# GNN layer and routed experts on one core: fill-up writes moved to SyncE, expert-tile pieces moved within the last pair's layers, seven unread products added

### Which function is being tuned?

```python
# N = 6250 nodes (padded to 6272), 206250 edges sorted by destination, all float32
xn = layernorm(x)
agg = segment_sum(xn[src] * edge_weight[:, None], dst) + epsilon * xn
h = relu(layer_norm(agg @ w1.T + b1, g1, beta1))     # 256 -> 512
h = relu(layer_norm(h @ w2.T + b2, g2, beta2))       # 512 -> 256
x = x + h
xt = layernorm(x)
probs = softmax(xt @ Wr + br)                        # 8 experts
top_p, top_idx = top_k(probs, 2)
weights = top_p / top_p.sum()
xe = layernorm(xt) * ln_g[e] + ln_b[e]
y[e] = gelu(xe @ W1[e] + b1[e]) @ W2[e] + b2[e]      # 256 -> 1024 -> 256
out = x + sum over the 2 chosen experts of weight * y[expert]
```

### Which lines change?

Five things differ. The eight writes of `pad` rows behind the ends of the queues are issued by SyncE, one at each of eight offsets from 40.2 to 44.4, and no longer by ScalarE at offset 37. Tile 83 is turned and has the first half of its up before the last pair's first item; its second half, its gelus, down and out are moved too. Tile 84 keeps its ups near their place, and its two gelus, down and out move back. VectorE loads the two offsets for the last window's sum 6 steps before the end of the edges and not 3. Tile 85 and the tail keep their offsets. Seven 128x512 products, which nothing reads, are added to TensorE's order at five offsets.

```diff
--- before.py
+++ after.py
@@ -26,6 +26,7 @@
 FIRST_MOE = 92
 LATE_MOE = 62
 AMONG = 36
+WARM = ((10.9, 2), (14.9, 1), (25.9, 2), (28.9, 1), (33.9, 1))
 MOE_EVERY = 14
 TAIL_EVERY = 6
 MAYBE = 4
@@ -37,8 +38,8 @@
 Spots = namedtuple("Spots", "turn scale up0 gelu0 up1 gelu1 down0 down1 out add")
 EVEN = Spots(0, 1, 3, 5, 5, 7, 8, 11, 13, 27)
 TAIL = Spots(0, 1, 3, 5, 4.5, 6.5, 11, 12.5, 14, 15)
-BETWEEN = (Spots(1, 1.5, 6, 8.5, 12.5, 13.5, 18.2, 18.4, 26.5, 27.5),
-           Spots(12.7, 14, 18.6, 20.5, 18.8, 22.5, 29.2, 29.4, 33, 34),
+BETWEEN = (Spots(-3, -2.5, -0.5, -0.3, 6, 9, 12.2, 18.2, 24.5, 25.5),
+           Spots(12.1, 13.3, 18.4, 27.2, 18.6, 31.2, 29.2, 34, 36.2, 37),
            Spots(26.5, 27.5, 29.6, 31.5, 35.5, 36.2, 37, 38.5, 40.5, 41.5))
 
 
@@ -353,6 +354,12 @@
                     for i in range(2):
                         sp.dma_start(stage[i][2 * P:3 * P, :], pad[:, :]).then_inc(s_tail_clear, 16)
                     sp.dma_start(queue[E * CAP:E * CAP + P, :], pad[:, :]).then_inc(s_pad_rows, 16)
+                if q == NQ - 1:
+                    for e in range(E):
+                        yield at + 40.2 + 0.6 * e
+                        sp.wait_ge(s_ends, 1)
+                        n = sp.value_load(ends[0:1, e:e + 1], min_val=0, max_val=E * CAP)
+                        sp.dma_start(queue[bass.ds(n, P), :], pad[:, :]).then_inc(s_pad_rows, 16)
                 if q < NS:
                     for i in range(m):
                         yield at + 42 + 2 * i
@@ -486,12 +493,6 @@
                         for b in range(2):
                             ins = nc.scalar.copy(rows[:, i, 1, b, :], node[b][:, 0:ROW])
                         ins.then_inc(s_copied, 1)
-                if q == NQ - 1:
-                    yield at + 37
-                    act.wait_ge(s_ends, 1)
-                    for e in range(E):
-                        n = act.value_load(ends[0:1, e:e + 1], min_val=0, max_val=E * CAP)
-                        act.dma_start(queue[bass.ds(n, P), :], pad[:, :]).then_inc(s_pad_rows, 16)
 
             def scale_rows(j):
                 act.wait_ge(s_xt, j + 1)
@@ -739,6 +740,13 @@
                 if part == 1:
                     ins.then_inc(s_f2, 1)
 
+            def keep_warm():
+                for offset, n in WARM:
+                    yield plan.beat[-1] + offset
+                    pe.wait_ge(s_window, W)
+                    for _ in range(n):
+                        nc.tensor.matmul(window[0][:, :], ident, w1_sb[:, 0:HID], start=True, stop=True)
+
             def tile_work(j):
                 at = plan.spots[j]
                 yield at.turn
@@ -756,7 +764,7 @@
                 yield at.down1
                 down(j, 1, e)
 
-            weave([pair(q) for q in range(NQ)] + [tile_work(j) for j in range(plan.SURE)], step, ET)
+            weave([pair(q) for q in range(NQ)] + [tile_work(j) for j in range(plan.SURE)] + [keep_warm()], step, ET)
             for j in range(plan.SURE, SLOTS):
                 more = pe.alloc_register(f"more_pe{j}")
                 pe.reg_mov(more, j)
@@ -887,7 +895,7 @@
 
             def window_sums():
                 for i in range(W):
-                    yield edge_steps(i) - 3
+                    yield edge_steps(i) - (3 if i < W - 1 else 6)
                     lo = dve.value_load(cols[0:1, i:i + 1], min_val=0, max_val=(AGG - 1) * D)
                     hi = dve.value_load(cols[0:1, W + i:W + i + 1], min_val=0, max_val=(AGG - 1) * D)
                     yield edge_steps(i) + (1 if i < W - 1 else -0.5)
```

### What does the profiler show before the change?

How to read it: one execution, slowest core, us unless ns; L and a number is a source line. 1 busy time by engine, 2 the same in 40 slices (tenths; PEclk the granted TensorE clock), 3 DMA queues, 4 the chain that set the end, 5 groups by cost and what they waited for, 6 DMA issues and landing times.

```text
span 2465.0 us, 40920 instructions
## 1 busy us (share of the span) xinstructions
PE 2030.5 (82%) x9926; PEld 1614.8 (66%) x9926; DVE 1299.3 (53%) x4835; ACT 652.1 (26%) x1579; POOL 1715.8 (70%) x1728
## 2 busy tenths in 40 slices
PE   0677768788888898888798888898888998888797
PEld 0344436477777677676577677777777777776686
DVE  6355465465557456546456556555646555555311
ACT  4101002022223232222123232322423322223342
POOL 0777777777777777777777777777777777774121
PEclk9788888798999999999899999999999999898899
DMA  9954545666766766766666766777675766765463
GB/s 311 308 163 131 157 144 169 174 189 183 218 202 194 211 199 190 207 187 203 179 197 195 215 194 192 224 216 196 196 230 162 237 184 194 203 194 168 135 200 90
DMA packets 225484, 476.88 MB, mean 193 GB/s; under 512 B 42336, under 2 KB 140256, under 8 KB 219488
## 3 DMA queue, kind: packets, MB, share of 16 engines
q0 software_dynamic: 92592, 225.96, 34.6%
q1 hardware_dynamic: 131504, 247.16, 30.7%
q10 hardware_dynamic: 1152, 1.07, 0.1%
HBM read 426.62 MB, written 95.33 MB: 212 GB/s over the span
## 4 chain that ended last, share of the span: by engine, by line
PE 32%; POOL 18%; DMA 12%; issue 8%; DVE 5%; SPq 1%; ACT 1%; ACTq 1%; DVEq 0%; POOLq 0%
POOL gathered L562 16%; DMA gathered<-normed_nodes,src_sb 11%; PE window L631 9%; PE up L727 8%; PE down_bank L738 8%; PE node L655 2%; POOL out L587 2%; PE node L673 1%; DVE select L867 1%; DVE n_stats L917 1%; PE node L707 1%; PE node L687 1%; PE node L665 0%; DMA sorted_rows<-rows 0%; DMA out<-y_sb,goes_to 0%
## 5 line engine op out<-in xcount | busy, mean ns | idle before, releaser
L562 POOL DMA_INDIRECT gathered<-normed_nodes,src_sb x1612 | 1542.8, 957 | 544.3 <-issue 503.4
L631 PE MATMUL window<-gathered,select 128*128 128x256 f32 x3224 | 993.7, 425 | 288.6 <-DMA gathered<-normed_nodes,src_sb 252.7
L867 DVE TENSOR_SCALAR select<-const,rel_sb,wgt_sb 128x128 f32<-128x128 f32 x1612 | 546.8, 365 | 871.5 <-PE window L631 825.5
L631 PEld LDWEIGHTS window<-gathered,select 128*128 128x128 f32 x3224 | 603.8, 208 | 540.1 <-issue 303.1
L727 PEld LDWEIGHTS up<-xt,w_now 128*128 128x128 f32 x3296 | 424.7, 206 | 62.0 <-ACT xt L503 52.6
L727 PE MATMUL up<-xt,w_now 128*128 128x128 f32 x3296 | 436.6, 291 | 30.9 <-ACT xt L503 30.6
L738 PE MATMUL down_bank<-w_all,hid_t 128*128 x1648 | 401.5, 388 | 9.1 <-ACT hid_t L514 5.3
L738 PEld LDWEIGHTS down_bank<-w_all,hid_t 128*128 128x128 f32 x1648 | 315.3, 195 | 66.3 <-issue 25.7
L514 ACT ACTIVATE hid_t<-up,small 128x128 f32<-128x128 f32 x824 | 234.5, 369 | 305.7 <-PE up L727 294.2
L587 POOL DMA_INDIRECT out<-y_sb,goes_to x103 | 164.8, 1600 | 185.6 <-DVE y_sb L1109 156.3
L503 ACT ACTIVATE xt<-xt_bank,small 128x128 f32<-128x128 f32 x206 | 83.1, 453 | 421.2 <-issue 246.4
(11 more groups left out here) (162 smaller groups left out, 1350.2 us busy)
## 6 DMA issues: line engine op xcount, KB each, us to landing
w_now<-expert_w SPq DMA_DIRECT2D x103, 1024.0 KB, 7.3
expert_queues<-sorted_rows SPq DMA_DIRECT2D x360, 130.0 KB
gathered<-normed_nodes,src_sb POOLq DMA_INDIRECT x1612
x_in<-expert_queues SPq DMA_DIRECT2D x103, 130.0 KB, 3.9
bias<-expert_b SPq DMA_DIRECT2D x103, 128.0 KB, 5.1
sorted_rows<-rows SPq DMA_DIRECT2D x45, 260.0 KB
w_all<-expert_w SPq DMA_DIRECT2D x8, 1024.0 KB, 16.4
w_all<-x SPq DMA_DIRECT2D x7, 896.0 KB, 11.8
```

The source lines that it names most:

```text
L562: pool.indirect_dma_start(gathered[:, n % RING, :], None, x_scratch, bass.IndirectOffsetOnAxis(ap=src_sb[:, n:n + 1], axis=0)).then_inc(s_ ...
L631: nc.tensor.matmul(window[i % 2][:, 0:D], select[:, n % SELS, :], gathered[:, n % RING, :], start=(n % WINDOW == 0), stop=(n + 1 == edge_s ...
L867: dve.tensor_scalar(select[:, n % SELS, :], iota, rel_sb[:, n:n + 1], wgt_sb[:, n:n + 1], ALU.is_equal, ALU.mult).then_inc(s_select, 1)
```

### What were the times without the change?

| | before |
|---|---|
| median of 3 runs | 2461.91 us (2459.1 to 2464.97) |
| the profiled execution | 2466.89 us |
| its span | 2465.0 us |
| TensorE matmul busy | 2030.5 us (82%) |
| VectorE busy | 1299.3 us (53%) |
| ScalarE busy | 652.1 us (26%) |
| GpSimd busy | 1715.8 us (70%) |
| granted TensorE clock, mean | 0.914 of full |

### Faster or slower?

The kernel now needs 0.68% less time.

The changed kernel takes 2445.48 us (median; single runs 2442.78 to 2449.34) against 2463.03 us for the kernel before, timed beside it: 17.6 us less, a ratio of 0.9932 with a 95% interval of 0.9913 to 0.9951. Timed a second time it took 2446.06 us against 2461.21 us, ratio 0.9935 (0.9922 to 0.9949). The profiled execution took 2442.78 us, its span is 2441.0 us. That is 24 us less than the profiled execution of the kernel before; 5 of them lie ahead of the last window product and are not put down to the change.

The account below looks back on a forecast made before the run. A last-pair chain through TensorE, VectorE and ScalarE, then 17 expert tiles bound by TensorE. Terms 2 + 0.7 + 4.5 + 9 + 2 - 1 give about 17 us, from 2461.9 to 2445 us; 8 in 10 between 2438 and 2455.

Parts of the forecast that it names:

- The stretch between the last pair's counting product: Between counting product and first tail tile: of 15.1 us, about 6 us are left with the writes on SyncE; 9 us saved.
- do no harm there: Opposite case, in the tail: writes on SyncE hold back tiles 88 to 90, TensorE waits some 20 us, 2466 us; slower 0.03.
- Half of the 4.2 us lost at lower clock in the first two tail tiles: First two tail tiles' ups: with no long idle ahead, about half of 4.2 us comes back, 2 us.
- Taking the gelus from between the square roots: Last pair's layers: VectorE's two waits shrink by 4.1 and 1.8 us, the moved gelu returns some 2.4; 4 to 5 us remain.
- The first half of tile 83, moved ahead of the layers: Start of last pair's layers: busy TensorE makes the first product 2 us shorter, a shorter queue before the second saves 0.7.
- VectorE's earlier loads of the two offsets for the last window's sum: In TensorE's idle before the last pair: the earlier offset loads on VectorE gain little more.
- The seven products: Unread products on TensorE fall into waits; at most 1 us of them shows.

### Why was the prediction right, and which of its terms were off?

The forecast was 2445 us, between 2438 and 2455; measured were 2445.5 and 2446.1 us. Part of that closeness is luck: two terms came out too large and another too small, and they made up for each other.

**The main cause is the place of the eight fill-up writes.** On ScalarE, each with a register load ahead of it, they took 9.23 us between the last gelu of one expert tile and the input scale of the next, and TensorE idled 8 us for that scale. With them put back on ScalarE and all else as changed the kernel took 2458.5 us, 13 of 17.6 us lost. Moved alone on the kernel before, they gave 2453.1 us against 2462.8 us, 9.7 us. The two figures differ since part of the gain in clock, 1.6 us in the second tail tile, came only with the other parts of the change in place.

- *The stretch between the last pair's counting product (it counts the rows of each expert) and the first tail tile was to shrink by 9 us.* It went from 15.10 to 7.08 us, 8.0 us. The mechanism is as forecast; the remainder is 7 us and not 6. That the writes, 8.59 us of SyncE now, do no harm there is also as forecast: TensorE has no idle in the 111.82 us that follow from the third tail tile's up.
- *Half of the 4.2 us lost at lower clock in the first two tail tiles was to come back.* All came back: 18.19 us became 13.94, 4.3 us. The term was mis-sized. The writes' move alone brought 2.6 of them (15.58 us). With the writes back on ScalarE the ups behind the idle took 6.74 and 5.47 us again, against 3.73 and 3.84 us in the changed kernel. The Trainium skill, in TensorE: Matmul & The Clock Gate, Part 1: The HAM clock gate, says that an idle array drops to 1.2 GHz and needs activity to return to 2.4 GHz. The trace agrees: the granted clock is 0.71 in the idle and 0.75 in the two tiles behind it, and 1.00 in the two tiles of the changed kernel.
- *Taking the gelus from between the square roots was to give 4 to 5 us.* From the second product of the last pair's layers to the count, 27.5 us (2301.50 - 2273.97) became 22.5 us (2291.16 - 2268.67), and 23.6 us in a second execution. VectorE's waits of 4.45 and 2.93 us for ScalarE became 0.36 and none, and came back as 4.47 and 2.93 us with the tiles in their old places. The size is right, by two misses that cancelled: the second of these waits gave back all of its 2.93 us and not 1.8, and VectorE's wait for the exponential, behind the gelu moved there, grew by 3.2 us (1.12 to 4.35) and not 2.4. With only the tiles back in their old places the stretch took 27.6 us again.
- *The first half of tile 83, moved ahead of the layers, was to make their start 2.7 us shorter, and VectorE's earlier loads of the two offsets for the last window's sum were to gain little. This step failed.* From the last window product to the second product of the layers, 19.8 us stayed 19.5 us in one execution and became 17.8 us in another. TensorE was busy ahead of the layers, but tile 83's up and gelu came in the way of the pair's own transposes and their copy: the first product started 6.31 us after the last window product, against 3.16 us with the tiles back in their old places and VectorE's earlier loads kept, and 5.50 us in the kernel before. So the earlier loads gained 2.3 us, and the moved pieces spent these and 0.8 us more. And the clock was not safe for it: the layers' first four products took 5.40 us in one execution and 3.70 us in another of the same kernel.
- *The seven products were to show by at most 1 us.* Left out, the kernel took 2447.2 and 2447.6 us, against 2445.5 and 2446.1 us with them. They lengthen the chain up to the count by about 1.1 us, and the second tail tile's up takes 3.84 us with them and 5.4 us without. So they do not cost on balance, as the forecast had it, and seem worth 1.5 us: both pairs of medians have it so, but single runs overlap, and the two executions that are alike in the layers' first product show 0.4 us.

The sum by the profiles: 5.4 to 6.0 us up to the count, 8.0 us to the first tail tile, 4.3 us in the first two tail tiles, about 18 us from the last window product on. Another 1.3 us, which nothing had forecast, is the landing of the last output write (5.15 us in the kernel before, 3.76 and 3.91 us in the changed one); it differs by 0.7 us between two executions of one kernel, and its cause is open. The times themselves differ by 15 to 18 us. The profile of the kernel before is of an execution 4 us above its median, so its clock-dependent stretches may be somewhat long. With the tiles back in their old places the kernel took 2449.3 us, 3 to 4 us more than the changed kernel; how much of that belongs to which piece was not tried, nor were the earlier loads taken out alone.

### What carries over to other kernels?

Ask of every DMA issue with a run-time address which engine's stream it stands in, and what stands behind it there: eight writes that were needed only four tiles later held up ScalarE's stream for 9 us, and through it TensorE. Price such an idle with its echo in the clock, here another 2.6 us with the writes moved alone and 4.6 us with them put back. And when work is moved into an idle ahead of a chain, follow it through the second engine that it uses: the idle was TensorE's, but the work's gelu stood ahead of the chain's copy on ScalarE.

### What did the runs show that was not expected?

- The same four 128x512 products of the same program took 5.40 us in one execution and 3.70 us in another, behind the same order of work and the same 1.92 us of idle. One profile does not tell whether a stretch behind a short idle is at full clock. The Trainium skill, in TensorE: Matmul & The Clock Gate, Part 1: The HAM clock gate, says that the number of slow products at a kernel's start varies from run to run of one kernel. Here such a difference stands in the middle of a kernel.
- Behind a wait of 2.5 us, the same in all kernels, tile 87's up took 3.84 us in two executions, both of the changed kernel, and 5.34 to 5.47 us in the six others. So the length of the wait does not decide it; what does was not tried.
- A switch of ScalarE's function costs its table load and no more here: in the kernel before a gelu ended at 2286.23 us, the load ran from 2286.25 for 1.28 us, and the square root started at 2287.54. The Trainium skill, in ScalarE: Activation LUTs, What ACT_TABLE_LOAD costs, has the same 1283 ns and a drain of about 1380 ns beside it; the drain does not show in this place, and the measurement decides.
